# A DLRM tower on one core: the low part of the one-hot tables read from PSUM, ids laid out per partition, and layer two between the parts of the last gram

**Trace summary.** One profiled execution on the slowest core, in us unless ns is written; L12 is line 12 of the kernel. 1 busy time (PEld: TensorE's weight loads), 2 busy tenths in 40 slices (PEclk: granted clock), 3 DMA queues, 4 the chain that ended last, 5 costly groups with the idle time before them and its releaser, 6 DMA issues.

```text
span 119.9 us, 3511 instructions
## 1 busy us (share of the span) xinstructions
PE 103.8 (87%) x1520; PEld 83.2 (69%) x1520; DVE 59.8 (50%) x138; ACT 52.5 (44%) x87; POOL 74.8 (62%) x68
## 2 busy tenths in 40 slices
PE   6999999998498719999994599999978999729993
PEld 2348878885486518888873587899867998519890
DVE  2399989999987891199500061064006403005130
ACT  4077299987807751299522112035202624201212
POOL 2378877887887787778876777767777730000000
PEclk9999999999999985999999859999999999996799
DMA  2687999776678281213121221212112110000000
GB/s 37 243 220 176 389 367 299 214 199 205 190 274 273 79 298 44 64 47 111 27 66 48 57 59 49 64 51 60 55 49 70 45 44 0 0 5 5 5 0 1
DMA packets 6903, 13.46 MB, mean 112 GB/s; under 512 B 1992, under 2 KB 3912, under 8 KB 6888
## 3 DMA queue, kind: packets, MB, share of 16 engines
q1 hardware_dynamic: 4824, 9.17, 23.5%
q0 software_dynamic: 1920, 3.94, 11.9%
q10 hardware_dynamic: 144, 0.13, 0.5%
HBM read 13.23 MB, written 0.00 MB: 110 GB/s over the span
## 4 chain that ended last, share of the span: by engine, by line
POOL 40%; PE 38%; issue 12%; DMA 6%; ACT 1%
POOL rows L268 40%; PE wide_ps L571 10%; PE wide_ps L539 9%; PE bank_ps L584 6%; PE wide_ps L565 5%; DMA index<-ids_pt 3%; DMA rows<-tbl,index 3%; PE bank_ps L523 3%; PE bank_ps L550 2%; PE bank_ps L483 2%; PE bank_ps L593 2%; ACT h L332 1%; ACT T L307 0%; ACT y L338 0%
## 5 line engine op out<-in xcount | busy, mean ns | idle before, releaser
L268 POOL DMA_INDIRECT rows<-tbl,index x60 | 73.9, 1232 | 21.3 <-issue 18.0
L424 DVE TENSOR_SCALAR onehot<-ids_bc,row_id 128x512 fp32r<-128x512 int16 x81 | 33.3, 485 | 10.0 <-PE wide_ps L510 6.9
L506 PE MATMUL wide_ps<-onehot,hi 128*128 128x512 f32 x92 | 24.9, 416 | 0.0
L510 PE MATMUL wide_ps<-onehot,lo 128*128 128x512 f32 x92 | 22.7, 390 | 0.0
L506 PEld LDWEIGHTS wide_ps<-onehot,hi 128*128 128x128 f32 x92 | 17.6, 198 | 3.9 <-ACT hi L284 0.4
L510 PEld LDWEIGHTS wide_ps<-onehot,lo 128*128 128x128 f32 x92 | 17.3, 188 | 3.7
L284 ACT ACTIVATE hi<-raw 128x1024 fp32r<-128x1024 f32 (+1 forms) x11 | 12.1, 1098 | 14.8 <-PE wide_ps L510 10.1
L523 PE MATMUL bank_ps<-ident,rows 128*128 128x128 f32 x60 | 9.6, 287 | 8.2 <-DMA rows<-tbl,index 8.2
L307 ACT ACTIVATE T<-bank_ps 128x512 f32<-128x512 f32 (+1 forms) x16 | 8.9, 569 | 16.3 <-PE bank_ps L523 16.3
L539 PE MATMUL wide_ps<-T 128*27 128x27 f32 x1024 | 12.7, 196 | 3.4 <-issue 2.3
L470 DVE TENSOR_SCALAR h<-wide_ps,bias 128x128 f32<-128x128 f32 x16 | 4.5, 344 | 21.5 <-PE wide_ps L571 21.5
(11 more groups left out here) (31 smaller groups left out, 55.4 us busy)
## 6 DMA issues: line engine op xcount, KB each, us to landing
raw<-tbl SPq DMA_DIRECT2D x9, 512.0 KB, 4.5
ids_bc<-ids_small SPq DMA_DIRECT2D x10, 128.0 KB, 4.7
raw<-tbl SPq DMA_DIRECT2D x2, 640.0 KB, 3.8
rows<-tbl,index POOLq DMA_INDIRECT x60, 3.4
w1z<-W SPq DMA_DIRECT2D x3, 234.0 KB
w<-W SPq DMA_DIRECT2D x2, 256.0 KB
dense_sb<-dense_t SPq DMA_DIRECT2D x1, 256.0 KB, 6.4
w1d<-W SPq DMA_DIRECT2D x1, 256.0 KB
```

Source lines behind the costliest of these rows:

```text
L268: nc.gpsimd.indirect_dma_start(out=rows[:, t, s, :], out_offset=None, in_=tables[n], in_offset=bass.IndirectOffsetOnAxis(ap=index[:, t, n: ...
L424: nc.vector.tensor_scalar(onehot[:, j % 2, c, :], ids_bc[:, j, :], row_id[:, kind(j), c:c + 1], None, ALU.is_equal).then_inc(onehot_ready, 1)
L506: nc.tensor.matmul(bank, hi[:, j % 2, c * D:(c + 1) * D], onehot[:, j % 2, c, :], start=(c == 0), stop=False)
L510: last = nc.tensor.matmul(bank, lo[:, j % 2, c * D:(c + 1) * D], onehot[:, j % 2, c, :], start=False, stop=(c == n - 1))
```

**Starting point.**

| what | value |
|---|---|
| median of 3 runs (119.72 to 122.78) | 120.61 us |
| profiled execution: time, span of the trace | 121.7 us, 119.9 us |
| TensorE busy | 103.8 us (87%), 1520 matmuls |
| VectorE busy | 59.8 us (50%) |
| ScalarE busy | 52.5 us (44%) |
| GpSimd busy | 74.8 us (62%), 73.9 us of it the 60 gathers |
| TensorE idle before the transposes of gathered rows (L523) | 8.2 us, ended by the rows' DMA |
| TensorE mean granted clock, 40 to 50 us | 0.83 |
| chain that ended last | GpSimd's gathers 40%, TensorE 38%, issue 12%, DMA 6%, ScalarE 1% of the span |

**Computes.**

```python
e = jnp.stack([tbl_0[ids[:, 0]], ..., tbl_25[ids[:, 25]]], axis=1)   # 512 x 26 x 128, float32
T = jnp.concatenate([r_dense[:, None, :], e], axis=1)                 # 512 x 27 x 128
Z = jnp.einsum('bnd,bmd->bnm', T, T)
z = Z[:, iu0, iu1]                                                    # the 351 pairs above the diagonal
h = jnp.concatenate([z, r_dense], axis=1)
h = jnp.maximum(h @ W_top1 + b_top1, 0.0)                             # 479 -> 512
h = jnp.maximum(h @ W_top2 + b_top2, 0.0)                             # 512 -> 256
y = h @ W_top3                                                        # 256 -> 1
```

**Patch.** TensorE copies the first 1024 columns of each table's high part into two PSUM banks, by two matmuls with a rounded identity, before the table's one-hot matmuls; VectorE's subtraction reads the high part from there (for a table of 1280 rows the last 256 columns are still read from SBUF). The two banks come from the ring of four that the transposed groups used, which has two banks while the tables run. The ids lie in DRAM once per partition instead of being broadcast by the DMA, and those of the first table are loaded by the queue of SyncE, ahead of the table. TensorE's warm-up is 16 matmuls instead of 24. Groups 4 and 5 stand one table later, group 8 stands behind the whole first gram, and layer one's dense part stands between that gram's halves. At the end, the last group is turned before layer two of tile 2, whose matmuls and layer three go between the parts of the last gram.

```diff
-WARM_UP = 24
+WARM_UP = 16
+HI_COPY = 1024
...
-    BEHIND_TABLE = {2: 0, 3: 1, 4: 2, 5: 3, 6: 4, 7: 5, 9: 6, 10: 7}
-    IN_GRAM = [8]
+    BEHIND_TABLE = {2: 0, 3: 1, 4: 2, 5: 3, 7: 4, 8: 5, 9: 6, 10: 7}
+    AFTER_GRAM = [8]
...
-    fills += [("h2", 2, n) for n in range(N2)] + [("y", 2), ("group", LAST)]
+    fills += [("group", LAST)] + [("h2", 2, n) for n in range(N2)] + [("y", 2)]
...
+    EARLY_FILLS = len(BEHIND_TABLE)
+    def bank_of(r):
+        return r % 2 if r < EARLY_FILLS else r % RING
+    def taken_before(r):
+        return max(r - 1, 0) if r < EARLY_FILLS else max(r - RING + 1, EARLY_FILLS)
...
+        hi_ps = bank_ps[:, 2:4, :].rearrange("p a n -> p (a n)")
+        ident_r = sb("ident_r", [P, P], F32R)
...
-                    sp.dma_start(ids_bc[:, i, :], ids_small[i:i + 1, :].broadcast_to([P, B])).then_inc(ids_in[i], 16)
+                    sp.dma_start(ids_bc[:, i, :], ids_small[:, i, :]).then_inc(ids_in[i], 16)
...
+            load_ids(0, 1)
             load_table(0)
...
-            act.dma_start(ids_bc[:, 0, :], ids_small[0:1, :].broadcast_to([P, B])).then_inc(ids_in[0], 16)
...
+            dve.wait_ge(ident_ready, 1)
+            nc.vector.tensor_copy(ident_r[:], ident[:]).then_inc(ident_rounded, 1)
...
                 n = CHUNKS[j] * D
-                nc.vector.tensor_tensor(lo[:, j % 2, 0:n], raw[:, j % RAW, 0:n], hi[:, j % 2, 0:n].bitcast(F32),
+                m = min(n, HI_COPY)
+                if m < n:
+                    nc.vector.tensor_tensor(lo[:, j % 2, m:n], raw[:, j % RAW, m:n], hi[:, j % 2, m:n].bitcast(F32),
+                                            ALU.subtract)
+                dve.wait_ge(hi_copied, j + 1)
+                nc.vector.tensor_tensor(lo[:, j % 2, 0:m], raw[:, j % RAW, 0:m], hi_ps[:, 0:m],
                                         ALU.subtract).then_inc(lo_ready, 1)
...
                 pe.wait_ge(hi_ready, j + 1)
+                if j == 0:
+                    pe.wait_ge(ident_rounded, 1)
+                else:
+                    pe.wait_ge(lo_ready, j)
+                for a in range(0, HI_COPY, 512):
+                    copied = nc.tensor.matmul(hi_ps[:, a:a + 512], ident_r[:], hi[:, j % 2, a:a + 512],
+                                              start=True, stop=True)
+                copied.then_inc(hi_copied, 1)
...
             gram(0, 0)
             gram(0, 1)
-            for n in IN_GRAM:
-                turn_group(n)
+            layer1_dense(0)
             gram(0, 2)
             gram(0, 3)
-            layer1_dense(0)
+            for n in AFTER_GRAM:
+                turn_group(n)
             idle_bank(("pairs", 0, 0), 4)
...
             turn_group(NEXT_TO_LAST)
-            for n in range(N2):
-                layer2(2, n)
-            layer3(2)
             idle_bank(("group", LAST), 4)
             turn_group(LAST)
-            for part in range(4):
-                gram(3, part)
+            gram(3, 0)
+            layer2(2, 0)
+            gram(3, 1)
+            layer2(2, 1)
+            gram(3, 2)
+            layer3(2)
+            gram(3, 3)
             layer1_dense(3)
```

More of the change, by code:

```diff
@@ L106, in dlrm_tower @@
     fills = [("group", n) for _, n in sorted(BEHIND_TABLE.items())]
-    fills += [("group", n) for n in IN_GRAM]
+    fills += [("group", n) for n in AFTER_GRAM]
     for t in (1, 2):
@@ L176, in dlrm_tower @@
         distance_ready = sem("distance_ready")
+        ident_rounded = sem("ident_rounded")
         hi_ready = sem("hi_ready")
+        hi_copied = sem("hi_copied")
         lo_ready = sem("lo_ready")
@@ L308, in take_group @@
                     slot_columns(t, slots),
-                    bank_ps[:, r % RING, 0:len(slots) * P].rearrange("d (s b) -> d b s", b=P),
+                    bank_ps[:, bank_of(r), 0:len(slots) * P].rearrange("d (s b) -> d b s", b=P),
                     ACT.Copy).then_inc(bank_taken, 1)
@@ L323, in take_pairs @@
                     act.wait_ge(h1_done, 2 * t)
-                nc.scalar.activation(zt[0:ZK, c, :], bank_ps[0:ZK, r % RING, 0:P], ACT.Copy).then_inc(bank_taken, 1)
+                nc.scalar.activation(zt[0:ZK, c, :], bank_ps[0:ZK, bank_of(r), 0:P], ACT.Copy).then_inc(bank_taken, 1)
             def relu_h2(t, n):
@@ L331, in relu_h2 @@
                     act.wait_ge(bank_ready, fill_of["y", t - 1] + 1)
-                nc.scalar.activation(h2[:, n, :], bank_ps[:, r % RING, 0:P], ACT.Relu, bias=bias2[:, n:n + 1]
+                nc.scalar.activation(h2[:, n, :], bank_ps[:, bank_of(r), 0:P], ACT.Relu, bias=bias2[:, n:n + 1]
                                      ).then_inc(bank_taken, 1)
@@ L337, in take_y @@
                 act.wait_ge(bank_ready, r + 1)
-                nc.scalar.activation(y[:, t * P:(t + 1) * P], bank_ps[0:1, r % RING, 0:P], ACT.Copy
+                nc.scalar.activation(y[:, t * P:(t + 1) * P], bank_ps[0:1, bank_of(r), 0:P], ACT.Copy
                                      ).then_inc(bank_taken, 1)
@@ L393, in _ @@
             take_group(NEXT_TO_LAST)
+            take_group(LAST)
             for n in range(N2):
@@ L396, in _ @@
             take_y(2)
-            take_group(LAST)
             repeat_columns(3)
@@ L488, in idle_bank @@
                 r = fill_of[what]
-                pe.wait_ge(bank_taken, r - RING + 1)
-                keep_warm(r % RING, count)
+                pe.wait_ge(bank_taken, taken_before(r))
+                keep_warm(bank_of(r), count)
             def one_hot(j):
@@ L519, in turn_group @@
                 pe.wait_ge(rows_in[n], 16 * len(slots))
-                if r >= RING:
-                    pe.wait_ge(bank_taken, r - RING + 1)
+                if taken_before(r):
+                    pe.wait_ge(bank_taken, taken_before(r))
                 for i, s in enumerate(slots):
-                    last = nc.tensor.transpose(bank_ps[:, r % RING, i * P:(i + 1) * P], rows[:, t, s, :], ident[:])
+                    last = nc.tensor.transpose(bank_ps[:, bank_of(r), i * P:(i + 1) * P], rows[:, t, s, :], ident[:])
                 last.then_inc(bank_ready, 1)
@@ L544, in turn_pairs @@
                 r = fill_of["pairs", t, c]
-                pe.wait_ge(bank_taken, r - RING + 1)
+                pe.wait_ge(bank_taken, taken_before(r))
                 pe.wait_ge(pairs_ready, ZC * t + c + 1)
-                nc.tensor.transpose(bank_ps[0:ZK, r % RING, 0:P], pairs[:, c * ZK:(c + 1) * ZK], ident[:]
+                nc.tensor.transpose(bank_ps[0:ZK, bank_of(r), 0:P], pairs[:, c * ZK:(c + 1) * ZK], ident[:]
                                     ).then_inc(bank_ready, 1)
@@ L583, in layer2 @@
                         pe.wait_ge(h1_relu, N1 * t + c + 1)
-                    last = nc.tensor.matmul(bank_ps[:, r % RING, 0:P], w2[:, c, n * P:(n + 1) * P], h1[:, c, :],
+                    last = nc.tensor.matmul(bank_ps[:, bank_of(r), 0:P], w2[:, c, n * P:(n + 1) * P], h1[:, c, :],
                                             start=(c == 0), stop=(c == N1 - 1))
@@ L591, in layer3 @@
                 for c in range(N2):
-                    pe.wait_ge(bank_taken, max(fill_of["h2", t, c], r - RING) + 1)
-                    last = nc.tensor.matmul(bank_ps[0:1, r % RING, 0:P], w3[:, c:c + 1], h2[:, c, :],
+                    pe.wait_ge(bank_taken, max(fill_of["h2", t, c] + 1, taken_before(r)))
+                    last = nc.tensor.matmul(bank_ps[0:1, bank_of(r), 0:P], w3[:, c:c + 1], h2[:, c, :],
                                             start=(c == 0), stop=(c == N2 - 1))
@@ L669 @@
         "ids_pt": np.ascontiguousarray(ids.reshape(B // P, P, N).transpose(1, 0, 2)),
-        "ids_small": np.ascontiguousarray(ids[:, small].T).view(np.int16)[:, 0::2].copy(),
+        "ids_small": np.ascontiguousarray(np.broadcast_to(
+            np.ascontiguousarray(ids[:, small].T).view(np.int16)[None, :, 0::2], (P, len(small), B))),
         "W1": np.concatenate([W1[pair_rows(features)], W1[pairs:]], axis=0),
```

**Predicted.** TensorE was taken as busy through the tables except for waits on rows from stretched gathers; 8.2 + 1 + 1 - 5.4, nearly 5 us, plus 0.7 at the end, some 5.6 off 120.6, gave 114.9 us, range 111.8 to 118.2.

**Outcome.** New time over old: 0.937, so faster.

The changed kernel takes 112.59 us (four runs, 111.84 to 113.25); the kernel before, on the same chip, took 119.72 to 123.23 us in four runs, with a median of 121.69. Some executions of a kernel, of the kernel before above all, run some per cent longer than its others; the ratio, 0.937 with an interval of 0.925 to 0.948, and the measured times of the experiments leave them out, which leaves 119.72 and 120.61 us of the kernel before, 120.17 in the middle. So the gain is 7.6 us. The profiled executions took 121.7 us before and 111.84 us after, and their traces lie 9.9 us apart.

A forecast was written before the change was run, and what follows sets the result against it.

The forecast's parts named there:

- The waits for rows and the copies: TensorE's tables: 8.2 us of waits for gathered rows removed, 22 copies at 0.25 us, 5.4 us, added.
- reading one from PSUM ends this: VectorE's subtraction: one PSUM operand stops GpSimd standing still; 11 x 1.1 us, about 10 to 12 us off the gathers' end.
- The wait feared as a lockstep: Tables: subtraction and TensorE's copies wait for each other, 0.7 us per table, 8 us in all, ending at 123.5 us; slower: 0.04.
- The start: Start of the kernel: the shorter warm-up lets the first table start about 1 us earlier.
- The ids' layout: Loading of the ids: the changed layout was counted as nothing.
- The end: Last gram: layer two fills time between gram parts, hiding 0.38 us for ReLU and some small waits, 0.7 us gained.
- The places of the groups: Transposed groups: if gathers stay stretched, later places hide part of the copies and the kernel ends near 119 us.

**Why the prediction was right, and where its reason was wrong.**

The forecast was 114.9 us, faster; the measured 112.59 us lies within its range of 111.8 to 118.2. The forecast gain was some 5.7 us, the measured one 7.6. In part this is luck: the earlier end of the gathers was put down to a PSUM operand and came mostly from a wait that the forecast had counted only as a danger, and the term for the start was too small.

**The main cause.** The kernel is faster because TensorE no longer waits for gathered rows (8.2 us before, none after) and no longer runs in stretches at a lowered clock (mean granted clock 0.957 before, 1.0 after), and because its tables start 2.3 us earlier; 5.2 us of copies were paid for that. The rows are in time because the gathers end at 85.0 instead of 96.9 us. And the gathers are faster mainly because the subtraction now waits for something: without the copies, with the subtraction right behind the compares, they ended at 96.7 us and the kernel took 0.984 of its time before; with nothing added to that but VectorE's wait for its own compares, they ended at 84.3 us and the kernel took 0.93.

**The waits for rows and the copies** (8.2 us off, 5.4 us on) were sized well: 8.2 us, and 5.2 to 5.9.

**The step that failed** is "reading one from PSUM ends this", as the source of 11 subtractions that give back 1.1 us each. That the operand in PSUM ends the hold is borne out: a gather that started 0.61 us into the subtraction took 0.94 us in the changed kernel, and one 0.41 us into a subtraction with both operands in SBUF took 1.73. But it is not where most of the gain came from. With all else of the change and the operand back in SBUF, the gathers ended at 88.6 us, 3.6 us later, and the kernel took 113.25 us, with no wait for rows. What the PSUM operand would give without the wait was not tried.

What counts is whether a gather can start while VectorE stands idle in front of the subtraction. A gather that started 0.12 us after a subtraction with two SBUF operands took 2.02 us; one that started 0.11 us before such a subtraction, with VectorE idle, took 0.95, and the subtraction its usual 1.23. To be ahead is not enough. The gather at 39.34 us in the kernel before, from which the prediction took its 2.32 us, also started ahead of its subtraction, by 0.28 us, but under the compares, whose last one ended at 36.84 + 2.87 = 39.71 us:

```profile
36.84 2.87 DVE L424 TENSOR_SCALAR onehot<-ids_bc,row_id 128x512 fp32r<-128x512 int16 x7 [1.43 <-PE wide_ps L510]
```

With the same lead of 0.28 us and VectorE idle in front, a gather of the kernel without copies took 0.95 us.

The Trainium skill, page "SBUF — State Buffer", section "SBUF: two separate sides", calls the pair of ports that VectorE and GpSimd share an exclusive lock: whichever starts first has it for its whole instruction, and the other fully blocks. Of VectorE's instructions it counts those in a 2-port performance mode and, against a GpSimd operation that reads SBUF, those with two SBUF inputs. The held gather agrees with that, at 2.02 us: 1.09 us of its subtraction were left (to 19.61 + 1.21 = 20.82 us), and 0.94 more are 2.03. The gather that goes first does not show the other half: the subtraction beside it still took 1.23 us, and 1.25 where both started at 46.75 us.

A table's compares and subtraction, back to back, took 3.91 us (15.70 to 19.61 in the run without copies is one such period), and gathers slipped behind the subtraction's start. With the wait they took 4.12 us (46.75 to 50.87), three gathers fitted the period (0.94, 0.97 and 1.28 us, with 0.30 us behind each, are 4.09), and the next one started with the next subtraction. The two gathers of equal lead speak for the gap itself; what this rhythm adds was not tried apart.

**The wait feared as a lockstep** (the subtraction waiting for TensorE's copy, up to 8 us lost) was what helped. Nothing came of its price: with the wait, TensorE's tables follow one another without idle time.

**The start** was put at 1 us; it was 2.3 us, and the second gram still starts 2.4 us earlier than with 24 warm-up matmuls (64.56 against 66.99). With those the kernel took 117.59 us, 5 us more; what made the other half is open.

**The ids' layout** was counted as nothing. With the old loading the gathers started 2.1 us later, the first copies 0.7 us later, and the kernel took 113.81 us, 1.2 us more, a difference that the intervals do not show.

**The end** was put at 0.7 us. The stretch from the second gram to the end is 2.0 us shorter between the two traces, but 1.3 us of that are stops of TensorE that the profile names only "issue" (3.3 us before, 2.0 after). With layer two back in its old place the kernel took 0.939 of the time before, against 0.937, so no share of this part is shown.

**The places of the groups** gave nothing that can be measured: with the old places the kernel took 112.67 us.

**What to carry to other kernels.**

Where GpSimd issues gathers beside VectorE, look at each instruction of two SBUF operands for idle time of VectorE in front of it, in which a gather can start; the overlap alone does not tell. Before paying an engine for moving an operand, try a wait in front of the instruction: here one line took the gathers' end from 96.7 to 84.3 us, and the copies (5.2 us of TensorE) did no better. And when a change adds both work and a wait, undo them one at a time: the copies without their wait left 0.98 of the time before, the wait without the copies 0.93.

**What the runs showed of the hardware that was not expected.**

The first gather, which waits for the 52 KB of indices, started at 2.8 to 3.0 us in all kernels whose ids lie per partition in DRAM and come by one queue, and at 4.75 to 5.1 us in those that broadcast them, the first on ScalarE's queue. Layout and queue were not tried apart.

A VectorE instruction with two SBUF operands and a gather can run at full speed side by side: 1.25 and 0.94 us, both started at 46.75 us, with VectorE idle just before.

TensorE's unexplained stops ("issue") add up to 2.6 to 5.7 us in the traces of these kernels. Two kernels within 0.1 us of each other in time, the changed one and that with the old places, have 2.6 and 4.3 us of them.
